# First mixture of experts: rows turned on VectorE in 32x32 blocks, results copied on ScalarE, longer rings for gate and up

**Profiler page.** The page is one execution under the profiler, slowest core; times in us unless marked ns, Lnnn a source line. Parts: engine busy times, 40 slices in busy tenths (PEclk is TensorE's granted clock), DMA queues, the critical chain, the costliest instruction groups (busy, mean ns, idle before and its releaser), DMA issues.

```text
span 1588.7 us, 34711 instructions
## 1 busy us (share of the span) xinstructions
PE 1472.2 (93%) x11398; PEld 1256.8 (79%) x11399; DVE 1021.1 (64%) x2541; ACT 629.3 (40%) x1441; POOL 836.1 (53%) x782
## 2 busy tenths in 40 slices
PE   6788899999999989998569999999999999999996
PEld 6687878777777766665458998898998988998995
DVE  5674122267777658888766858577585776867663
ACT  4855012356666557766312222233222232232221
POOL 2127776356666615777735446355464454556432
PEclk8999679999999999999779999999999999999998
DMA  6724669855555455667472232222322313232210
GB/s 188 250 80 137 181 185 279 245 167 191 190 178 169 162 183 180 208 215 215 164 232 87 87 116 79 63 78 88 110 74 76 108 62 105 81 114 90 67 48 34
DMA packets 168830, 221.02 MB, mean 139 GB/s; under 512 B 30308, under 2 KB 126636, under 8 KB 168704
## 3 DMA queue, kind: packets, MB, share of 16 engines
q1 hardware_dynamic: 128912, 118.62, 26.0%
q0 software_dynamic: 35680, 100.41, 18.1%
q10 hardware_dynamic: 4112, 0.26, 0.2%
HBM read 133.14 MB, written 87.84 MB: 139 GB/s over the span
## 4 chain that ended last, share of the span: by engine, by line
PE 54%; DVE 5%; issue 2%; DMA 2%; SPq 1%; POOL 1%; ACT 0%; DVEq 0%; POOLq 0%; ACTq 0%
PE bank L1407 23%; PE bank L1394 23%; PE bank L1382 2%; PE bank L1290 1%; PE bank L1295 1%; PE bank L1278 1%; DVE xn L1843 1%; DMA yl<-expert_rows 1%; SPq L452 1%; DVE yb L1854 1%; DVE est L1814 1%; PE bank L1304 1%; PE bank L1340 1%; POOL dispatched L635 0%; PE bank L1269 0%
## 5 line engine op out<-in xcount | busy, mean ns | idle before, releaser
L977 ACT ACTIVATE hf<-bank,b1c 128x512 f32<-128x512 f32 x256 | 176.7, 690 | 542.3 <-PE bank L1394 455.4
L1407 PE MATMUL bank<-w2h,hTh 128*128 128x256 f32 x1024 | 292.3, 285 | 0.0
L1407 PE MATMUL bank<-w2h,hTl 128*128 128x256 f32 x1024 | 289.7, 283 | 0.0
L1407 PE MATMUL bank<-w2l,hTh 128*128 128x256 f32 x1024 | 289.7, 283 | 0.0
L693 POOL DMA_INDIRECT out_dram<-fp,idxu x128 | 131.2, 1025 | 220.4 <-DVEq L2018 183.3
L2002 DVE TENSOR_TENSOR hTl<-hf,hTh 128x512 fp32r<-128x512 f32 x256 | 237.8, 929 | 8.8
L685 POOL DMA_INDIRECT fp<-out_dram,idxu x128 | 135.9, 1062 | 173.5 <-DVEq L1992 86.2
L1394 PE MATMUL bank<-fTh,w1h 128*128 128x512 f32 x512 | 206.7, 404 | 7.8 <-issue 5.1
L1394 PE MATMUL bank<-fTl,w1h 128*128 128x512 f32 x512 | 203.7, 398 | 0.0
L1394 PE MATMUL bank<-fTh,w1l 128*128 128x512 f32 x512 | 203.0, 396 | 0.0
L600 POOL DMA_INDIRECT expert_rows<-ey,eidx x136 | 143.7, 1057 | 106.1 <-DVE ey L1770 68.7
(11 more groups left out here) (297 smaller groups left out, 2652.3 us busy)
## 6 DMA issues: line engine op xcount, KB each, us to landing
er<-dispatched SPq DMA_DIRECT2D x34, 518.0 KB
fr<-dispatched SPq DMA_DIRECT2D x32, 518.0 KB, 3.9
th<-conv_kernels SPq DMA_DIRECT2D x32, 512.0 KB, 7.1
yl<-expert_rows SPq DMA_DIRECT2D x16, 1024.0 KB, 7.8
wr<-in_L_ffn_w_dram POOLq DMA_DIRECT2D x14, 1024.0 KB, 5.7
turned_rows<-xt SPq DMA_DIRECT2D x32, 256.0 KB, 2.5
xr<-in_L_attn_x_dram SPq DMA_DIRECT2D x16, 512.0 KB
out_dram<-yb SPq DMA_DIRECT2D x8, 1024.0 KB, 7.5
```

The source lines that it names most:

```text
L977: nc.scalar.activation(hf[:, j % 2, :], bank[2 + j % 2][:, :], ACT.Relu, bias=b1c[:, ds(e, 1), j]).then_inc(sem("hf"), 1)
L1407: last = nc.tensor.matmul(o, x, y[r][:, j, :], start=(j == 0 and i == 0 and a % 2 == 0), stop=(j == HK - 1 and i == 2), skip_group_check=True)
```

**Timings so far.**

- Time, median of 3 runs: 1590.93 us (1588.11 to 1595.26)
- Span of the profiled execution: 1588.7 us
- Lowest timed run, beside it: 1588.11 us
- TensorE busy over the span: 1472.2 us (93%)
- VectorE, ScalarE, GpSimd busy over the span: 1021.1, 629.3, 836.1 us
- 400 to 450 us: TensorE busy, instructions: 49.04 us, 252
- 400 to 450 us: VectorE, ScalarE, GpSimd busy: 36.28, 31.21, 33.00 us
- 400 to 450 us: granted clock, DMA share: 1.00, 0.58
- Landing of a 512 KB load of the convolution table, in 512-byte pieces: 7.1 us
- Queue q10 of the page: packets, MB, share of 16 engines' span: 4112, 0.26, 0.2%

**Reference program.**

```python
scores = jax.nn.sigmoid(x @ router_weight.T)
...
topk_idx = jax.lax.top_k(masked, TOPK)[1]        # 2 of 8 experts for each of 8192 tokens
...
g = jnp.einsum('th,ehi->tei', x, w_gate)         # h = 256, i = 128
u = jnp.einsum('th,ehi->tei', x, w_up)
y = jnp.einsum('tei,eih->teh', _silu(g) * u, w_down)
routed = jnp.einsum('teh,te->th', y, comb).reshape(b, s, h)
```

**Modification.** The loads of `er` become four loads `eq` of each group of four tiles, one to each quarter of the partitions (32 rows by 16 blocks, 64 of the 256 columns, so 256 bytes in one piece), and a load `em` of the three bookkeeping columns (12 bytes a row). VectorE turns them in 32x32 blocks straight into `eT`, which has four buffers, three tiles ahead. TensorE's `turn0` and ScalarE's copy of its result are gone. The rows of the gate and up weights are placed on partitions in the order that this turn gives, by sixteen loads. Gate and up go through banks 0 to 3 with four buffers of `esg` and `eh`. The result copy `ey` moves from VectorE to ScalarE. `dispe` and `disp0` are views of `dispatched`.

```diff
-        er = sb("er", [P, 2, 4, ROW], f32, cM)
-        eT = sb("eT", [P, 2, DK, P], f32, cM)
-        esg = sb("esg", [P, 2, I], f32, cM)
-        eh = sb("eh", [P, 2, I], f32, cM)
+        eq = sb("eq", [P, 2, 16, 2 * 32], f32, cM)
+        em = sb("em", [P, 2, 4, ROW - D], f32, cM)
+        eT = sb("eT", [P, 4, DK, P], f32, cM)
         ehT = sb("ehT", [P, 2, P], f32, cM)
         ey = sb("ey", [P, 2, 4, D], f32, cM)
         xr = sb("xr", [P, 4, D], f32, cM)
-        sb("zgap", [P, 640], f32, cM)
+        esg = sb("esg", [P, 4, I], f32, cM)
...
@@ -423,8 +425,12 @@
                 sp.wait_ge(sem("kpad_rows"), 32)
 
                 sp.wait_ge(sem("routed0"), 3)
-                for k, wd in ((0, wg_in), (1, wu_in)):
-                    sp.dma_start(wgu[:, :, k * I:(k + 1) * I], wd.rearrange("e (k p) i -> p (e k) i", p=P)).then_inc(sem("wgu_in"), 16)
+                for h, wd in ((0, wg_in), (1, wu_in)):
+                    rows_ = wd.rearrange("e (q k i) c -> q k i e c", q=4, k=DK)
+                    for q in range(4):
+                        for k in range(DK):
+                            sp.dma_start(wgu[32 * q:32 * q + 32, :, h * I:(h + 1) * I].rearrange("p (e k) c -> p e k c", k=DK)[:, :, k, :],
+                                         rows_[q, k]).then_inc(sem("wgu_in"), 16)
 
 
                 toep = bass.AP(kpad.tensor, 0, [[CG * 2 * P, NG], [1, P], [2 * P, CG], [1, P]])
@@ -438,9 +444,12 @@
 
                 sp.wait_ge(sem("y_ps"), NG)
                 sp.wait_ge(sem("rows_stored"), 1)
-                disp0 = disp[0:TRASH, :].rearrange("(u a p) c -> u p a c", p=P, a=4)
+                disp0 = disp[0:TRASH, D:ROW].rearrange("(u a p) c -> u p a c", p=P, a=4)
+                dispe = disp[0:TRASH, 0:D].rearrange("(u g j) (q c) -> u q j g c", g=16, j=32, q=4)
                 for r in range(2):
-                    sp.dma_start(er[:, r, :, :], disp0[r]).then_inc(sem(f"er_in{r}"), 16)
+                    for q in range(4):
+                        sp.dma_start(eq[32 * q:32 * q + 32, r, :, :], dispe[r, q]).then_inc(sem(f"eq_in{r}"), 16)
+                    sp.dma_start(em[:, r, :, :], disp0[r]).then_inc(sem(f"em_in{r}"), 16)
...
@@ -456,9 +465,12 @@
                     sp.wait_ge(sem(f"turned{j}"), 16 * (NT // 8))
                 turned_in(0)
                 def er_load(t, r):
-                    sp.wait_ge(sem("eT_ps"), t * 8 + (4 * r - 4))
+                    sp.wait_ge(sem("eT"), t * 8 + (4 * r - 4))
+                    for q in range(4):
+                        sp.dma_start(eq[32 * q:32 * q + 32, r, :, :],
+                                     dispe[ds(t * 2 + r, 1), q].rearrange("o j g c -> j (o g) c")).then_inc(sem(f"eq_in{r}"), 16)
                     sp.wait_ge(sem("e_idx"), t * 2 + (r - 1))
-                    sp.dma_start(er[:, r, :, :], disp0[ds(t * 2 + r, 1)].rearrange("o p a c -> p (o a) c")).then_inc(sem(f"er_in{r}"), 16)
+                    sp.dma_start(em[:, r, :, :], disp0[ds(t * 2 + r, 1)].rearrange("o p a c -> p (o a) c")).then_inc(sem(f"em_in{r}"), 16)
 
                 sp.dma_start(xr[:, :, :], x_h[0]).then_inc(sem("xr_in"), 16)
                 with sp.Fori(1, Q0 // 8 - 1) as t:
...
@@ -843,25 +855,37 @@
 
             nc.scalar.activation(warm[:, :], part[:, :], ACT.Silu)
 
-            def expert0(q, r, parts=(0, 1, 2)):
-                if 0 in parts:
-
-                    act.wait_ge(sem("eT_ps"), q + 1)
-                    if not isinstance(q, int) or q >= 2:
-                        act.wait_ge(sem("eg_ps"), q - 1)
-                    nc.scalar.activation(eT[:, r, :, :], bank[r][:, 0:DK * P].rearrange("p (k m) -> p k m", k=DK), ACT.Copy).then_inc(sem("eT"), 1)
-                if 1 in parts and (not isinstance(q, int) or q >= 1):
-
-                    act.wait_ge(sem("eg_ps"), q)
-                    if not isinstance(q, int) or q >= 3:
-                        act.wait_ge(sem("eh"), q - 2)
-                    nc.scalar.activation(esg[:, 1 - r, :], bank[3 - r][:, 0:I], ACT.Silu).then_inc(sem("esg"), 1)
-                if 2 in parts and (not isinstance(q, int) or q >= 2):
-
-                    act.wait_ge(sem("ehT_ps"), q - 1)
-                    if not isinstance(q, int) or q >= 4:
-                        act.wait_ge(sem("ey_ps"), q - 3)
-                    nc.scalar.activation(ehT[:, r, :], bank[4 + r][:, 0:P], ACT.Copy).then_inc(sem("ehT"), 1)
+            def gate0(q, a):
+
+                act.wait_ge(sem("eg_ps"), q + 1)
+                if not isinstance(q, int) or q >= 4:
+                    act.wait_ge(sem("eh"), q - 3)
+                nc.scalar.activation(esg[:, a % 4, :], bank[a % 4][:, 0:I], ACT.Silu).then_inc(sem("esg"), 1)
+
+            def turned0(q, a):
+
+                act.wait_ge(sem("ehT_ps"), q + 1)
+                if not isinstance(q, int) or q >= 2:
+                    act.wait_ge(sem("ey_ps"), q - 1)
+                nc.scalar.activation(ehT[:, a % 2, :], bank[4 + a % 2][:, 0:P], ACT.Copy).then_inc(sem("ehT"), 1)
+
+            def result0(q, a, t):
+
+                half = a // 4
+                if a % 4 == 0 and (not isinstance(t, int) or t):
+                    act.wait_ge(sem(f"e_out{half}"), t * 64)
+                act.wait_ge(sem("ey_ps"), q + 1)
+                nc.scalar.activation(ey[:, half, a % 4, :], bank[6 + a % 2][:, 0:D], ACT.Copy).then_inc(sem("ey"), 1)
+
+            def expert0(t, a):
+
+                loop, q = not isinstance(t, int), t * 8 + a
+                if loop or q < Q0:
+                    gate0(q, a)
+                if loop or 2 <= q < Q0 + 2:
+                    turned0(q - 2, (a - 2) % 8)
+                if loop or q >= 3:
+                    result0(q - 3, (a - 3) % 8, t - 1 if a < 3 else t)
 
             def z_norm(n, a):
 
@@ -874,14 +898,14 @@
                     last.then_inc(sem("z_rows"), 1)
 
             for q in range(16):
-                expert0(q, q % 2)
+                expert0(q // 8, q % 8)
             with act.Fori(2, Q0 // 8) as t:
                 for a in range(8):
-                    expert0(t * 8 + a, a % 2)
+                    expert0(t, a)
                     if 2 <= a < 6:
                         z_norm(t - 2, a - 2)
-            expert0(Q0, Q0 % 2, (1, 2))
-            expert0(Q0 + 1, (Q0 + 1) % 2, (2,))
+            for a in range(3):
+                expert0(Q0 // 8, a)
             for a in range(4):
                 z_norm(2 * NB - 1, a)
...
+            pe.wait_ge(sem("wgu_in"), 16 * 16)
 
...
@@ -1184,78 +1208,61 @@
 
                 return regs, read, value
 
-            def turn0(q, a, w):
-
-                r = a % 2
-                if a % 4 == 0:
-                    pe.wait_ge(sem(f"er_in{a // 4}"), w)
-                if not isinstance(q, int) or q >= 2:
-                    pe.wait_ge(sem("eT"), q - 1)
-                for k in range(DK):
-                    last = nc.tensor.transpose(bank[r][:, k * P:(k + 1) * P], er[:, a // 4, a % 4, k * P:(k + 1) * P], ident[:, :])
-                last.then_inc(sem("eT_ps"), 1)
-
-            def up0(q, r, e):
+            def up0(q, a, e):
                 pe.wait_ge(sem("eT"), q + 1)
-                if not isinstance(q, int) or q >= 2:
-                    pe.wait_ge(sem("eh"), q - 1)
+                if not isinstance(q, int) or q >= 4:
+                    pe.wait_ge(sem("eh"), q - 3)
                 for k in range(DK):
                     w = wgu[:, :, :].rearrange("p (e k) i -> p e (k i)", k=DK)[:, ds(e, 1), k * 2 * I:(k + 1) * 2 * I]
-                    last = nc.tensor.matmul(bank[2 + r][:, 0:2 * I], eT[:, r, k, :], w.rearrange("p o i -> p (o i)"),
+                    last = nc.tensor.matmul(bank[a % 4][:, 0:2 * I], eT[:, a % 4, k, :], w.rearrange("p o i -> p (o i)"),
                                             start=(k == 0), stop=(k == DK - 1))
                 last.then_inc(sem("eg_ps"), 1)
 
-            def back0(q, r):
+            def back0(q, a):
                 pe.wait_ge(sem("eh"), q + 1)
                 if not isinstance(q, int) or q >= 2:
                     pe.wait_ge(sem("ehT"), q - 1)
-                nc.tensor.transpose(bank[4 + r][:, 0:P], eh[:, r, :], ident[:, :]).then_inc(sem("ehT_ps"), 1)
-
-            def down0(q, r, e):
+                nc.tensor.transpose(bank[4 + a % 2][:, 0:P], eh[:, a % 4, :], ident[:, :]).then_inc(sem("ehT_ps"), 1)
+
+            def down0(q, a, e):
                 pe.wait_ge(sem("ehT"), q + 1)
                 if not isinstance(q, int) or q >= 2:
                     pe.wait_ge(sem("ey"), q - 1)
-                nc.tensor.matmul(bank[6 + r][:, 0:D], ehT[:, r, :], wdn[:, ds(e, 1), :].rearrange("p o d -> p (o d)"),
+                nc.tensor.matmul(bank[6 + a % 2][:, 0:D], ehT[:, a % 2, :], wdn[:, ds(e, 1), :].rearrange("p o d -> p (o d)"),
                                  start=True, stop=True).then_inc(sem("ey_ps"), 1)
 
-            def eight(t, first=False, last=False):
```

(116 more changed lines are left out.)

**Estimate beforehand.** TensorE was taken to bound the first mixture stage at 1.79 us a tile; four limits near 1.4 us gave 1.5, saving 0.29 times 136, 39 us. Less some pipeline filling, the forecast was 1556 us, between 1530 and 1607.

**After the run.** The edit cost 0.66% of the run time.

The kernel after took 1601.65 us in the median (1594.54 to 1609.52), the kernel before 1591.04 us (1586.52 to 1596.43), eleven runs each: a ratio of 1.0066, with a 95% interval of 1.0046 to 1.0086. The change made the kernel about 10.5 us slower. The kernel after's profiled execution took 1605.87 us, with a span of 1603.9 us.

What follows compares the result with a forecast made beforehand.

Steps and rivals of the forecast that it cites:

- the loads as a rate only: First mixture stage's loads: 5.4 us of every DMA engine for four tiles, 1.36 us a tile, with 256-byte packets at some 23 ns.
- the line that the prediction draws between its two packet prices: DMA loads: 256-byte price read between about 1 KB packets at 55 ns and 64-byte packets at about 12 ns.
- The strongest slower case: Loads: 256-byte packets cost 40 ns, loads need 2.1 us a tile, kernel about 1635 us; chance of slower overall 0.20.
- four limits near 1.4 us: First mixture stage after the change: TensorE 1.42, GpSimd 1.41, loads 1.36, VectorE 1.30 us a tile; 1.5 us a tile expected.
- the 39 us forecast: First mixture stage: 0.29 us less a tile, times 136 tiles, before some loss in filling the longer pipeline.
- the 0.15 us a tile beyond TensorE's own work: TensorE before the change: 0.15 us a tile waiting on VectorE's long steps, which four banks and deeper rings should mostly hide.
- TensorE's own saving: TensorE in the first mixture stage: two transposes fewer save 0.22 us, so an undisturbed tile goes from 1.64 to 1.42 us.
- the even trades: VectorE swaps a 0.42 us copy for a block turn of about the same time; ScalarE swaps 0.37 for 0.37 us.

**Why the prediction was wrong.**

**The main cause.** The kernel became 0.66% slower because VectorE, which now turns the rows, waited 1.4 us in every trip of eight tiles for a load that came late. SyncE's in-order queue had the residual rows' load ahead of it, and that load waited for an addition of VectorE; then its 512 KB stood ahead on the DMA engines too. With nothing changed but SyncE's order, so that the rows' load goes out when its buffer is free, the stage shrank from 258.2 to 238.6 us and the kernel became faster than before the change (0.9953, interval 0.9929 to 0.9977). With VectorE's work cut by 1.21 us a trip instead (the addition of the output bias left out), nothing was gained: 1.0071, and the wait grew from 1.4 to 2.9 us. So it was a ring of addition, issue, landing and turn, 15.27 us for eight tiles, and not the sum of VectorE's work. How the wait divides between the late issue (2.2 us after the buffer was free) and the residual rows' packets ahead of it (2.6 us) was not measured; the new order removed both.

The Trainium skill, page "DMA: Bandwidth & Descriptors", section "Anatomy of one DMA — SWDGE (gpsimd) path", notes that "any semaphore wait happens on the issuing sequencer before dispatch", the DMA engines themselves never waiting. The trace agrees, here for SyncE's queue: one wait of SyncE held two loads, and the second went out 2.2 us after its buffer was free.

**The step that failed: the loads as a rate only.** The prediction priced the loads by what they occupy, 23 ns for a 256-byte piece and 1.36 us a tile, found that this fits beside the other engines, and stopped. The price was good: the runs give about 20 ns (the line that the prediction draws between its two packet prices gives 21, not 23), and the DMA share of 0.76 over 200 us with 104 turned tiles is 1.46 us a tile. It never asked when the load can start and how long it takes to land, 7.04 us from its first issue, of which 2.30 us is the issue of four transfers. The turn stands deep in VectorE's queue, so a late load stops everything behind it. Before the change the rows were awaited on TensorE, in whose waits from 350 to 550 us they do not appear.

**The strongest slower case named the wrong thing.** It had the 256-byte piece at 40 ns and the kernel at 1635 us (its 8.5 us for four tiles is reached only if the 12-byte pieces cost 40 ns as well). The slower side came true by another way, with pieces at 20 ns. With pieces of 1,024 bytes and the same engine work the wait was still 0.8 us a trip and the kernel at 1.0035 of before, so size was the smaller part of the wait. The same page of the Trainium skill, in "Why small descriptors are slow (HBM only)", puts the overhead of a 256-byte descriptor at three cycles on eight. The runs show a larger one against 1 KB pieces: 20 ns for 256 bytes and 55 ns for 1,024 are 0.078 and 0.054 ns a byte, 1.44 times as much.

**A second step: busy time taken for an engine's limit.** The prediction counted 1.30 us a tile of busy time for VectorE and 1.41 us for GpSimd, and so four limits near 1.4 us, and set 1.5 us a tile. VectorE also waits for its own results between dependent steps and for GpSimd's power. With the load in time a trip took 13.77 us, 1.72 us a tile, with VectorE busy 142.8 us of 200, or 9.8 us a trip, and GpSimd busy or at its issues 188.3 us of 200, 1.62 us a tile. With the bias addition gone as well the stage fell by a further 13.5 us, but that also shortened GpSimd's stores, from 1067 to 980 ns. So the next limit is VectorE's chain, GpSimd's or the two coupled; the runs do not tell them apart. The reordered kernel gained 7.7 us in the stage over the kernel before, not the 39 us forecast.

**A third: what held TensorE before.** The prediction laid the 0.15 us a tile beyond TensorE's own work to VectorE's long steps and expected deeper rings to win it. The kernel before without the bias addition took 0.9991 of the time of before, so taking out one long step won nothing. The trace shows another wait in its place: TensorE's weight loads waited 2.5 us of 200 for VectorE's product instead of 7.2, and 4.7 us for the rows, which they had not waited for before. What held TensorE stays open.

**What held.** TensorE's own saving was right: in the kernel with the new order and no bias addition, undisturbed tiles follow each other 1.40 us apart (446.13 and 447.53 us), where 1.42 was worked out and 1.64 read before. VectorE's turn at 435 ns against a copy of 420, and ScalarE's copy at 383 ns against 371, were the even trades that they were taken for. The work did leave TensorE; the wait for rows and the chains of VectorE and GpSimd took more than it freed.

**Luck.** The measured 1601.65 us lies inside the stated 1530 to 1607 us, yet the forecast was 1556 us, a faster kernel, and no step of it says how the kernel would become slower by so little. That the range holds the result is luck.

**What to carry to other kernels.**

When a consumer of loaded data moves to another engine, draw the ring of its buffer in time (freed, issued, landed, read) with the in-order queue that issues the load, and not only the share of the DMA engines: here the place of one other load in that queue was worth 1.1% of the kernel's time, 19.6 us of the stage. Put in front of a load nothing that waits for a later event than the load itself does. It is worth looking for such a wait before the change too: here the rows were already issued behind the same wait, and TensorE began to wait for them once VectorE had less to do. And take an engine's chain, with its gaps and the waits for its own results, as its limit, not its busy time.

**What the runs showed of the hardware.**

Leaving a VectorE step out shortened GpSimd's indirect stores. The profile's mean of one over the whole stage went from 1057 to 993 ns in the kernel before, from 1105 to 1021 ns in the kernel after, and from 1067 to 980 ns with the new order. On the timeline of the kernel after the long ones are those that meet VectorE's 1024-wide additions:

```profile
448.59 1.51 POOL L612 DMA_INDIRECT expert_rows<-ey,eidx  x1 [0.30 <-issue]
...
451.98 1.21 DVE L1791 TENSOR_TENSOR xn<-xn,bo 128x1024 f32 x1
...
452.34 1.69 POOL L612 DMA_INDIRECT expert_rows<-ey,eidx  x1 [0.97 <-DVEq L1746]
...
454.33 0.96 POOL L612 DMA_INDIRECT expert_rows<-ey,eidx  x1 [0.30 <-issue]
```

An undisturbed store takes 0.96 us. The one at 452.34 us overlaps the bias addition by 0.85 us and takes 0.73 us more; the one at 448.59 us overlaps the residual addition by 0.67 us and takes 0.55 us more. The Trainium skill, page "GPSIMD Engine Reference", section "Specifications", names contention of the two engines' SBUF interfaces for VectorE instructions with two SBUF inputs, and these additions are such; the trace agrees.

Issues cost SyncE time of their own: 0.37 us for the one load of four tiles before, 2.30 and 1.99 us for the four loads of the two groups of a trip in 256-byte pieces, 1.88 and 1.82 us in 1,024-byte pieces.
